# Second expert product of a routed feed-forward kernel: high and low weights side by side, one 512-column product into two halves of a PSUM bank, joined by VectorE

## The chip, the cores and the metric

The kernel runs on one core of one Trainium2 chip. The metric is the device time of one execution in microseconds (us), as the median of several runs; lower is better.

## What is computed

The reference has two parts. The first turns `x` (32 x 256 rows of 256) into `z`: each batch's rows are scaled by its condition vector, multiplied by a 256x256 weight and scaled again. The second is a mixture of 8 experts over the 8192 rows of `z`, of which each row takes its best two:

```python
route_w = softmax(z @ Wr + br); mask = the top two of 8
routed  = route_w * mask / sum
h       = relu(z @ W1[e] + b1[e])            # 256 -> 1024
expert  = h @ W2[e] + b2[e]                  # 1024 -> 256
out     = x + sum over e of routed[e] * expert[e]
```

All is float32. TensorE multiplies here in a reduced form of it (float32r in the code), so the kernel splits each operand into a high part (the value rounded to that form) and a low part (the rest), and adds three products: high by high, high by low, low by high.

## The kernel before

Up to about 128 us the kernel computes `z` and the routing, sorts the (row, expert) pairs into blocks of 384 rows that all belong to one expert, and writes index tables. `z` lies in device memory. The rest of the time is a loop over these blocks. With the inputs used there are 47 of them; block 0 is written out ahead of the loop ("fresh"), 46 are in it. The number is a value that each engine reads at run time.

One block `b`, whose 384 rows are Q = 3 tiles of 128:

- **GpSimd** gathers the block's rows of `z` from device memory into `z_row` (`gather`, L462) and, when the block before has its result, adds that result onto the output rows (`scatter_add`, L475).
- **TensorE** (`block_of_pe`, L1126) goes over HC = 8 chunks `c` of 128 hidden units. `first_product(b, c)` (L1099) is 6 products of 384 columns (2 halves of the input by 3 combinations, L1108 to L1110) into one of three banks `h_ps`. `second_product(b, c - 2)` (L1113) follows two chunks behind: for each of the 3 row tiles three products of 256 columns, L1121 to L1123, all into the first 256 columns of that tile's own bank `y_ps[q]`; the stationary operand is the hidden chunk (`h_hi` twice, then `h_lo`), the moving one the weights (`w_hi`, `w_lo`, `w_hi`). Over the 8 chunks they add up in the bank. The order of a block in the loop is thus: first products 0 and 1, the transposes of the next block's rows (`transpose_z`, L1084, six of 128x128), first product 2, second product 0, first 3, second 1, and so on to first 7, second 5, second 6, second 7.
- **ScalarE** (`block_of_act`, L598) applies bias and relu from `h_ps` into `h` (L605), rounds the weights into `w_hi` (L589), scales the bias row `b2_r` by each row's routing weight (L613), and rounds `z_hi` of the next block (L596).
- **VectorE** (`block_of_dve`, L952) rounds `h` into `h_hi` (L961), subtracts into `h_lo` (L963), makes `w_lo` (L920) and `z_lo` (L926), and at the start of each block's turn runs `y_of(b - 1)` (L937): three instructions `y = y_ps * r_cur + b2_r` (L943), one for each row tile.

The order on each engine is the order of the code; engines meet only by semaphores. Two of them matter at the start of a block. VectorE's program there reads:

```python
y_of(b - 1)                 # waits until the last second product of b-1 has ended
weights_of_block(b, fresh)  # r_cur <- r_next, waits for y of b-1
for c in range(HC):         # h_hi, h_lo of chunk c
```

and TensorE's second product of the new block begins with

```python
pe.wait_ge(s_hlo, b * HC + c + 1)
if c == 0 and not fresh:
    pe.wait_ge(s_y, b * Q)
```

So second product 0 of block `b` needs VectorE to have read the sums of block `b - 1` out of the banks and, in VectorE's order behind that, to have made `h_hi` and `h_lo` of chunk 0. Between the end of block `b - 1` and that point TensorE has first products 0, 1 and 2 and the six transposes.

Of the kernel before, what the change touches and what calls it, by code (L numbers as in the profile page):

```python
# [5 lines left out]
def bass_adaln_moe_ffn(  # L6
# [24 lines left out]
    f32 = mybir.dt.float32  # L31
    f32r = mybir.dt.float32r
    bf16 = mybir.dt.bfloat16
    i32 = mybir.dt.int32
    ALU = mybir.AluOpType
    ACT = mybir.ActivationFunctionType
# [3 lines left out]
    P = 128  # L40
    T, D = x.shape
# [7 lines left out]
    NQ = experts.shape[1]  # L49
    CQ = HC // NQ  # L50
    QW = experts.shape[3]
    W1Q = DC * CQ * P
    TOPK = 2
    Q = (out.shape[0] - T) // P
# [31 lines left out]
    with ctx:  # L86
        def sb(name, shape, dt, stack=ctx):
            return stack.enter_context(nc.sbuf_tensor(name, shape, dt))

        def sem(name):  # L90
            return ctx.enter_context(nc.semaphore(name))
# [13 lines left out]
        start = ExitStack()  # L105
# [5 lines left out]
        raw = [sb(f"raw{k}", [P, QW], f32) for k in range(NQ)]  # L111
# [67 lines left out]
        w_m = [sb(f"w_m{u}", [P, 2, DC, ZW], f32r, stage_a) for u in range(2)]  # L179
        stage_a.close()  # L180
        stage_b = ExitStack()
        w_hi = [sb(f"w_hi{k}", [P, QW], f32r, stage_b) for k in range(NQ)]
        w_lo = [sb(f"w_lo{k}", [P, QW], f32r, stage_b) for k in range(NQ)]
        stage_r = ExitStack()
        seen = sb("seen", [P, E * NT + 1], f32, stage_r)
        columns = sb("columns", [P, E * NT], f32, stage_r)
# [18 lines left out]
        z_hi = sb("z_hi", [P, DC, TB], f32r, stage_b)  # L205
        z_lo = sb("z_lo", [P, DC, TB], f32r, stage_b)
        y = sb("y", [P, Q, D], f32, stage_b)
        b2_r = sb("b2_r", [P, Q, D], f32, stage_b)
        r_next = sb("r_next", [P, Q], f32, stage_b)
        r_cur = sb("r_cur", [P, Q], f32, stage_b)  # L210
# [13 lines left out]
        y_ps = [bank[NHP + q] for q in range(Q)]  # L224
# [55 lines left out]
        s_whi = sem("s_whi")  # L280
# [5 lines left out]
        s_put = sem("s_put")  # L286
# [8 lines left out]
        s_hhi = sem("s_hhi")  # L295
        s_hlo = sem("s_hlo")
        s_h2 = sem("s_h2")
        s_y = sem("s_y")

        N_CONST = 17  # L300
# [4 lines left out]
        def back(c):  # L305

            return NHP if c >= NHP else c + 1 + (HC - 1 - c) % NHP
# [196 lines left out]
        def _(act):  # L504
# [80 lines left out]
            def weights_hi(b, k, e, fresh):  # L585
                act.wait_ge(s_raw[k], e * 16 + 16)
                if not fresh:
                    act.wait_ge(s_h2, (b - 1) * HC + (k + 1) * CQ)
                act.activation(w_hi[k][:], raw[k][:], ACT.Copy).then_inc(s_whi, 1)  # L589

            def z_hi_of(b, fresh):
                act.wait_ge(s_zt, b + 1)
# [5 lines left out]
            def block_of_act(b, fresh):  # L598
                e = expert_of(act, b)
                e_next = expert_of(act, b + 1)  # L600
                for c in range(HC):
                    act.wait_ge(s_h1, b * HC + c + 1)
                    if not (fresh and c < NHP):
                        act.wait_ge(s_hlo, b * HC + c + 1 - back(c))
                    act.activation(h[c % NHP][:], h_ps[c % NHP][:, 0:TB], ACT.Relu,  # L605
                                   bias=b1_all[:, ds(e, 1), c]).then_inc(s_relu, 1)
                    if c == 0:
                        weights_hi(b, 2, e, fresh)
                    if c == 1:

                        act.wait_ge(s_rcur, b + 1)
                        for q in range(Q):
                            act.activation(b2_r[:, q, :], b2_all[:, ds(e, 1), :].rearrange("p a d -> p (a d)"),  # L613
                                           ACT.Copy, scale=r_cur[:, q:q + 1]).then_inc(s_b2r, 1)
                    if c == 2:
                        weights_hi(b, 3, e, fresh)
                    if c == 4:
                        weights_hi(b + 1, 0, e_next, False)
                    if c == 5:
                        weights_hi(b + 1, 1, e_next, False)  # L620
                z_hi_of(b + 1, False)
# [10 lines left out]
        def _(dve):  # L632
# [18 lines left out]
            for c in range(DC):  # L651
                for u in range(2):
                    dve.tensor_tensor(out=w_m[u][:, 1, c, 0:D], in0=w_sb[:, c, :],
                                      in1=w_m[u][:, 0, c, 0:D].bitcast(f32), op=ALU.subtract).then_inc(s_w, 1)
# [11 lines left out]
                              in1=wr_sb[:].unsqueeze(2).to_broadcast([P, DC, B, E]), op=ALU.mult).then_inc(s_d, 1)  # L666
# [8 lines left out]
            for c in range(DC):  # L675
                dve.tensor_tensor(out=m_all[:, 1, c, :], in0=m_ps[c][:, 0:B * E],
                                  in1=m_all[:, 0, c, :].bitcast(f32), op=ALU.subtract).then_inc(s_w, 1)
# [117 lines left out]
            def e_major(a):  # L795
                return a[:, 0:E * NT].rearrange("p (e n) -> p e n", e=E)
# [19 lines left out]
            def signal(ins, s):  # L816
# [5 lines left out]
                                     in1=start_e.unsqueeze(2).to_broadcast([P, E, NT]), op=ALU.subtract), s_place)  # L822
# [7 lines left out]
                                     in1=steps[:].unsqueeze(1).to_broadcast([P, E, NJ]), op=ALU.is_gt), s_block)  # L830
# [14 lines left out]
                                     in1=nb_end[:].unsqueeze(1).to_broadcast([P, MAXB + 1, E]), op=ALU.is_ge), s_block)  # L845
# [14 lines left out]
            for k in range(NQ):  # L860
# [3 lines left out]
                                            scalar=float(Q), in1=e_major(col_i), op0=ALU.mult, op1=ALU.add), s_block)  # L864
# [8 lines left out]
            for half in range(2):  # L873
# [3 lines left out]
                                     op0=ALU.mult, op1=ALU.subtract).then_inc(s_negrow, 1)  # L877

            for k, is_mine in enumerate((first, second)):
                dve.tensor_tensor(out=hot[:, k, :, 0, :, 1], in0=is_mine[:],  # L880
                                  in1=over[:, k, :].unsqueeze(2).to_broadcast([P, NT, E]), op=ALU.mult).then_inc(s_hot, 1)
            signal(dve.scalar_tensor_tensor(out=row[:], in0=over[:], scalar=-float(P), in1=place[:],
                                            op0=ALU.mult, op1=ALU.add), s_place)
# [7 lines left out]
            for n, g in enumerate(DVE_GROUPS):  # L891
                if n >= HOT:
                    dve.wait_ge(s_part, DVE_GROUPS[n - HOT] + 1)
                dve.tensor_tensor(out=row_hot[n % HOT][:].rearrange("p t k r -> p k t r"),
                                  in0=iota_row[:].unsqueeze(1).unsqueeze(1).to_broadcast([P, TOPK, TG, P]),
                                  in1=row[:, :, g * TG:(g + 1) * TG].unsqueeze(3).to_broadcast([P, TOPK, TG, P]),
# [7 lines left out]
            for g in range(POOL_COLS, NTG):  # L904
# [5 lines left out]
                                          op0=ALU.is_equal, op1=ALU.mult), s_dec)  # L910
            dve.scalar_tensor_tensor(out=idx_all[:, 0:NSC], in0=free_id[:], scalar=-1.0, in1=table_ps[:, 0:NSC],
                                     op0=ALU.add, op1=ALU.add).then_inc(s_idx, 1)
# [4 lines left out]

            def weights_lo(b, k):
                dve.wait_ge(s_whi, b * NQ + k + 1)
                dve.tensor_tensor(out=w_lo[k][:], in0=raw[k][:], in1=w_hi[k][:].bitcast(f32),  # L920
                                  op=ALU.subtract).then_inc(s_wlo, 1)

            def z_lo_of(b):
# [13 lines left out]
            def y_of(b):  # L937

                dve.wait_ge(s_h2, (b + 1) * HC)
                dve.wait_ge(s_b2r, (b + 1) * Q)  # L940
                dve.wait_ge(s_put, (b + 1) * (16 * Q))
                for q in range(Q):
                    dve.scalar_tensor_tensor(out=y[:, q, :], in0=y_ps[q][:, 0:D], scalar=r_cur[:, q:q + 1],  # L943
                                             in1=b2_r[:, q, :], op0=ALU.mult, op1=ALU.add).then_inc(s_y, 1)

            def weights_of_block(b, fresh):
                dve.wait_ge(s_rnext, b + 1)
# [34 lines left out]
            with dve.Fori(1, n) as b:  # L982
                block_of_dve(b, False)
            y_of(last_of(dve))

        @block.tensor
        def _(pe):

            pe.wait_ge(s_ys, 3)
            for oc in range(DC):  # L990
                for c in range(DC):
                    ins = pe.matmul(d_ps[:, oc * B:(oc + 1) * B], w2_sb[:, c, oc * P:(oc + 1) * P], ys2[:, c, :],
                                    start=(c == 0), stop=(c == DC - 1))
# [97 lines left out]
            def w1(part, c, dc):  # L1091
                o = dc * CQ * P + (c % CQ) * P
                return part[c // CQ][:, o:o + P]

            def w2(part, c):
                o = W1Q + (c % CQ) * D
                return part[c // CQ][:, o:o + D]

            def first_product(b, c, fresh):  # L1099
                if c % CQ == 0:  # L1100
                    pe.wait_ge(s_wlo, (b + 1) * NQ + c // CQ + 1)
                if not (fresh and c < NHP):
                    pe.wait_ge(s_relu, b * HC + c + 1 - back(c))
                hp = h_ps[c % NHP][:, 0:TB]
                for dc in range(DC):
                    if c == 0:
                        pe.wait_ge(s_zlo, b * DC + dc + 1)
                    pe.matmul(hp, w1(w_hi, c, dc), z_hi[:, dc, :], start=(dc == 0), stop=False)  # L1108
                    pe.matmul(hp, w1(w_hi, c, dc), z_lo[:, dc, :], start=False, stop=False)  # L1109
                    ins = pe.matmul(hp, w1(w_lo, c, dc), z_hi[:, dc, :], start=False, stop=(dc == DC - 1))  # L1110
                ins.then_inc(s_h1, 1)

            def second_product(b, c, fresh):  # L1113
# [3 lines that stand above are left out]
                for q in range(Q):  # L1117
                    hi = h_hi[c % NHX][:, q * P:(q + 1) * P]
                    lo = h_lo[c % NHX][:, q * P:(q + 1) * P]
                    yp = y_ps[q][:, 0:D]  # L1120
                    pe.matmul(yp, hi, w2(w_hi, c), start=(c == 0), stop=False)  # L1121
                    pe.matmul(yp, hi, w2(w_lo, c), start=False, stop=False)  # L1122
                    ins = pe.matmul(yp, lo, w2(w_hi, c), start=False, stop=(c == HC - 1))  # L1123
                ins.then_inc(s_h2, 1)

# [62 lines left out]
```

## Time and profile before

| | |
|---|---|
| median of 3 runs | 988.41 us |
| the runs | 988.42, 987.13, 988.41 us |
| span of the profiled execution (first to last instruction) | 987.3 us |
| time of TensorE busy | 901.5 us (91%) |
| VectorE, ScalarE, GpSimd busy | 778.9, 552.5, 540.8 us |
| blocks of 384 rows | 47 |

The span of the profiled execution is 1.1 us under the median of the runs; no other time is reported for that execution. "Busy" of TensorE counts from the first start to the modelled end of overlapping products, so the duration of one matmul row (0.28 us) is longer than the distance to the next start (0.12 us); what a product costs in a stream is the distance between starts.

### The profile page before, as it was taken

What the parts mean: (1) busy time and instruction counts of PE and PEld (TensorE: products, weight loads), DVE (VectorE), ACT (ScalarE), POOL (GpSimd) and SP (SyncE); (2) the same over time, 40 slices, a digit from 0 to 9 for tenths busy, and PEclk for the clock granted to TensorE, in tenths of its full rate; (3) what the DMA queues carried; (4) which work ended last, traced back from release to release, by engine and by line L of the source; (5) the groups of instructions that cost most, each with busy time, mean ns of one, the idle gap of its engine ahead of it and who ended that gap; (6) DMA issues with size and microseconds to landing.
All of it is one profiled execution on the core that took longest, in us unless ns stands there. A gap on an engine that the chain in (4) does not pass through costs nothing.

```text
span 987.3 us, 21633 instructions
## 1 busy us (share of the span) xinstructions
PE 901.5 (91%) x6492; PEld 889.9 (90%) x6492; DVE 778.9 (79%) x1480; ACT 552.5 (56%) x950; POOL 540.8 (55%) x480
## 2 busy tenths in 40 slices
PE   5970259999999999999999999999999999999993
PEld 4970149999999999999999999999999999999993
DVE  3699737788887888878888888888888888888883
ACT  5850735565655656556565565555655556555561
POOL 5870834465564655646556465564655646556462
PEclk9995569999999999999999999999999999999997
DMA  7838752225233422342325223342343323523222
GB/s 245 313 129 302 235 193 49 43 43 139 37 48 87 85 50 41 55 123 43 54 36 130 48 43 54 77 89 48 43 87 87 47 49 43 140 33 47 49 42 22
DMA packets 47436, 87.13 MB, mean 88 GB/s; under 512 B 6592, under 2 KB 33760, under 8 KB 46656
## 3 DMA queue, kind: packets, MB, share of 16 engines
q0 software_dynamic: 27360, 38.36, 24.0%
q1 hardware_dynamic: 20064, 48.63, 14.5%
q8 instruction: 5, 0.08, 0.0%
q14 instruction: 7, 0.06, 0.0%
HBM read 59.00 MB, written 36.35 MB: 97 GB/s over the span
## 4 chain that ended last, share of the span: by engine, by line
PE 86%; issue 6%; POOL 2%; DVE 2%; DMA 2%; ACT 0%; DVEq 0%; POOLq 0%; SPq 0%; ACTq 0%
PE psum L1121 14%; PE psum L1123 13%; PE psum L1108 13%; PE psum L1109 13%; PE psum L1122 13%; PE psum L1110 13%; PE psum L1088 3%; POOL col_hot L453 1%; DMA x_buf<-in_xT 1%; PE psum L1016 1%; DMA z_row<-z_rows,idx_get 1%; PE psum L1017 1%; PE psum L1018 1%; POOL z_row L467 0%; POOL out L480 0%
## 5 line engine op out<-in xcount | busy, mean ns | idle before, releaser
L605 ACT ACTIVATE h<-psum,b_all 128x384 f32<-128x384 f32 x376 | 218.4, 581 | 326.8 <-PE psum L1110 254.9
L1123 PE MATMUL psum<-w_hi,h_lo 128*128 128x256 f32 x1128 | 317.7, 282 | 0.0
L1121 PE MATMUL psum<-w_hi,h_hi 128*128 128x256 f32 x1128 | 317.4, 281 | 0.0
L1122 PE MATMUL psum<-w_lo,h_hi 128*128 128x256 f32 x1128 | 317.3, 281 | 0.0
L480 POOL DMA_INDIRECT out<-y,idx_put x141 | 269.4, 1911 | 67.6 <-POOL idx_put L476 37.2
L1108 PE MATMUL psum<-z_hi,w_hi 128*128 128x384 f32 x752 | 259.7, 345 | 1.3 <-DVE z_lo L926 1.3
L1109 PE MATMUL psum<-z_lo,w_hi 128*128 128x384 f32 x752 | 255.1, 339 | 0.0
L1110 PE MATMUL psum<-z_hi,w_lo 128*128 128x384 f32 x752 | 254.7, 339 | 0.0
L920 DVE TENSOR_TENSOR w_lo<-raw,w_hi 128x1024 fp32r<-128x1024 f32 x190 | 233.0, 1227 | 26.7 <-ACT w_hi L589 26.7
L963 DVE TENSOR_TENSOR h_lo<-h,h_hi 128x384 fp32r<-128x384 f32 x376 | 210.0, 559 | 13.0
L467 POOL DMA_INDIRECT z_row<-z_rows,idx_get x144 | 178.3, 1238 | 69.4 <-POOL idx_get L463 38.3
L1123 PEld LDWEIGHTS psum<-w_hi,h_lo 128*128 128x128 f32 x1128 | 213.8, 190 | 0.0
L1121 PEld LDWEIGHTS psum<-w_hi,h_hi 128*128 128x128 f32 x1128 | 213.1, 189 | 0.2 <-DVE h_lo L963 0.2
L1122 PEld LDWEIGHTS psum<-w_lo,h_hi 128*128 128x128 f32 x1128 | 212.8, 189 | 0.0
L589 ACT ACTIVATE w_hi<-raw 128x1024 fp32r<-128x1024 f32 x190 | 200.1, 1053 | 21.9 <-PE psum L1123 21.1
L961 DVE CAST h_hi<-h 128x384 fp32r<-128x384 f32 x376 | 153.9, 409 | 69.0 <-ACT h L605 67.3
L1108 PEld LDWEIGHTS psum<-z_hi,w_hi 128*128 128x128 f32 x752 | 143.3, 191 | 1.6 <-issue 1.6
L1109 PEld LDWEIGHTS psum<-z_lo,w_hi 128*128 128x128 f32 x752 | 143.3, 191 | 0.0
L1110 PEld LDWEIGHTS psum<-z_hi,w_lo 128*128 128x128 f32 x752 | 141.8, 189 | 0.0
L476 POOL COPY idx_put<-idx_all 128x3 int32 x47 | 8.7, 185 | 230.2 <-DVE y L943 230.2
L943 DVE SCALAR_TENSOR_TENSOR y<-psum,r_cur,b_r 128x256 f32<-128x256 f32 x141 | 59.5, 477 | 37.9 <-PE psum L1123 37.9
L613 ACT ACTIVATE b_r<-b_all,r_cur 128x256 f32 x141 | 61.2, 503 | 0.0
(144 smaller groups left out, 653.7 us busy)
## 6 DMA issues: line engine op xcount, KB each, us to landing
raw<-in_experts SPq DMA_DIRECT2D x32, 512.0 KB, 3.9
z_rows<-z_all SPq DMA_DIRECT2D x4, 2112.0 KB, 14.8
x_buf<-in_xT SPq DMA_DIRECT2D x16, 512.0 KB, 7.7
d_rep<-d_rows SPq DMA_DIRECT2D x4, 1056.0 KB, 9.7
z_row<-z_rows,idx_get POOLq DMA_INDIRECT x144, 2.8
out<-y,idx_put POOLq DMA_INDIRECT x141, 3.9
b_all<-in_b SPq DMA_DIRECT2D x1, 1024.0 KB, 9.0
z_rows<-zero SPq DMA_DIRECT2D x3, 132.0 KB, 15.1
```

Source lines behind the costliest of these rows:

```text
L467: pool.indirect_dma_start(out=z_row[:, q, :], out_offset=None, in_=z_rows, in_offset=bass.IndirectOffsetOnAxis(ap=idx_get[:, q:q + 1], axi ...
L480: pool.indirect_dma_start(out=out, out_offset=bass.IndirectOffsetOnAxis(ap=idx_put[:, q:q + 1], axis=0), in_=y[:, q, :], in_offset=None, c ...
L589: act.activation(w_hi[k][:], raw[k][:], ACT.Copy).then_inc(s_whi, 1)
L605: act.activation(h[c % NHP][:], h_ps[c % NHP][:, 0:TB], ACT.Relu, bias=b1_all[:, ds(e, 1), c]).then_inc(s_relu, 1)
L920: dve.tensor_tensor(out=w_lo[k][:], in0=raw[k][:], in1=w_hi[k][:].bitcast(f32), op=ALU.subtract).then_inc(s_wlo, 1)
L963: dve.tensor_tensor(out=h_lo[i][:], in0=h[c % NHP][:], in1=h_hi[i][:].bitcast(f32), op=ALU.subtract).then_inc(s_hlo, 1)
L1108: pe.matmul(hp, w1(w_hi, c, dc), z_hi[:, dc, :], start=(dc == 0), stop=False)
L1109: pe.matmul(hp, w1(w_hi, c, dc), z_lo[:, dc, :], start=False, stop=False)
L1110: ins = pe.matmul(hp, w1(w_lo, c, dc), z_hi[:, dc, :], start=False, stop=(dc == DC - 1))
L1121: pe.matmul(yp, hi, w2(w_hi, c), start=(c == 0), stop=False)
L1122: pe.matmul(yp, hi, w2(w_lo, c), start=False, stop=False)
L1123: ins = pe.matmul(yp, lo, w2(w_hi, c), start=False, stop=(c == HC - 1))
```

## The change

The tiles `w_hi[k]` and `w_lo[k]` become the two halves of one tile `w_both[k]`. In the second product the two products with `h_hi` as stationary operand become one: it moves 512 columns (256 of the high weights, then 256 of the low ones) and writes both halves of the bank. The product with `h_lo` stays as it is and goes into the first half. After the last chunk the first half holds high by high plus low by high, the second half high by low. VectorE joins them: three instructions first form `y_low = second half * r_cur + b2_r`, then three form `y = first half * r_cur + y_low`.

```diff
-        w_hi = [sb(f"w_hi{k}", [P, QW], f32r, stage_b) for k in range(NQ)]
-        w_lo = [sb(f"w_lo{k}", [P, QW], f32r, stage_b) for k in range(NQ)]
+        w_both = [sb(f"w_both{k}", [P, 2, QW], f32r, stage_b) for k in range(NQ)]
+        w_hi = [w_both[k][:, 0, :] for k in range(NQ)]
+        w_lo = [w_both[k][:, 1, :] for k in range(NQ)]
...
+        y_low = sb("y_low", [P, Q, D], f32, stage_b)
...
                 dve.wait_ge(s_h2, (b + 1) * HC)
                 dve.wait_ge(s_b2r, (b + 1) * Q)
-                dve.wait_ge(s_put, (b + 1) * (16 * Q))
                 for q in range(Q):
+                    dve.scalar_tensor_tensor(out=y_low[:, q, :], in0=y_ps[q][:, D:2 * D], scalar=r_cur[:, q:q + 1],
+                                             in1=b2_r[:, q, :], op0=ALU.mult, op1=ALU.add).then_inc(s_ylow, 1)
+                for q in range(Q):
+                    if q == 0:
+                        dve.wait_ge(s_put, (b + 1) * (16 * Q))
+                    dve.wait_ge(s_ylow, b * Q + q + 1)
                     dve.scalar_tensor_tensor(out=y[:, q, :], in0=y_ps[q][:, 0:D], scalar=r_cur[:, q:q + 1],
-                                             in1=b2_r[:, q, :], op0=ALU.mult, op1=ALU.add).then_inc(s_y, 1)
+                                             in1=y_low[:, q, :], op0=ALU.mult, op1=ALU.add).then_inc(s_y, 1)
...
+            def w2_both(c):
+                o = W1Q + (c % CQ) * D
+                return w_both[c // CQ][:, :, o:o + D]
...
                     yp = y_ps[q][:, 0:D]
-                    pe.matmul(yp, hi, w2(w_hi, c), start=(c == 0), stop=False)
-                    pe.matmul(yp, hi, w2(w_lo, c), start=False, stop=False)
+                    pe.matmul(y_ps[q].rearrange("p (a d) -> p a d", a=2), hi, w2_both(c), start=(c == 0), stop=False)
                     ins = pe.matmul(yp, lo, w2(w_hi, c), start=False, stop=(c == HC - 1))
```

TensorE's queue in a block of the loop, second product 0 (the shape is that of the moving operand, the weights), before:

```order
L1121 MATMUL psum<-w_hi,h_hi 128x256 [waits s_hlo]
L1122 MATMUL psum<-w_lo,h_hi 128x256
L1123 MATMUL psum<-w_hi,h_lo 128x256
L1121 MATMUL psum<-w_hi,h_hi 128x256
L1122 MATMUL psum<-w_lo,h_hi 128x256
L1123 MATMUL psum<-w_hi,h_lo 128x256
```

and with the change:

```order
L1133 MATMUL psum<-w_both,h_hi 128x512 [waits s_hlo]
L1134 MATMUL psum<-w_both,h_lo 128x256
L1133 MATMUL psum<-w_both,h_hi 128x512
L1134 MATMUL psum<-w_both,h_lo 128x256
L1133 MATMUL psum<-w_both,h_hi 128x512
L1134 MATMUL psum<-w_both,h_lo 128x256
```

Three products of 256 columns have become one of 512 and one of 256; the place of the second product between the first products and its wait are unmoved.

VectorE's queue at the start of a block of the loop, from the result of the block before to the first chunk's `h_lo`, before:

```order
L940 REGISTER_ALU [waits s_h2]
L941 REGISTER_ALU [waits s_b2r]
L943 SCALAR_TENSOR_TENSOR y<-psum,r_cur,b_r 128x256 [waits s_put]
L943 SCALAR_TENSOR_TENSOR y<-psum,r_cur,b_r 128x256 x2
L947 REGISTER_ALU
L950 COPY r_cur<-r_next 128x3 [waits s_y,s_rnext]
L958 REGISTER_ALU
L960 REGISTER_ALU [waits s_relu]
L961 CAST h_hi<-h 128x384 [waits s_h2]
L963 TENSOR_TENSOR h_lo<-h,h_hi 128x384 [waits s_hhi]
```

and with the change (from the wait ahead of the first `y` on; the three `y_low` instructions, L945, and a register instruction stand ahead of these rows):

```order
L950 ISA [waits s_put]
L951 SCALAR_TENSOR_TENSOR y<-psum,r_cur,y_low 128x256 [waits s_ylow]
L950 REGISTER_ALU
L951 SCALAR_TENSOR_TENSOR y<-psum,r_cur,y_low 128x256 [waits s_ylow]
L950 REGISTER_ALU
L951 SCALAR_TENSOR_TENSOR y<-psum,r_cur,y_low 128x256 [waits s_ylow]
L955 REGISTER_ALU
L958 COPY r_cur<-r_next 128x3 [waits s_y,s_rnext]
L966 REGISTER_ALU
L968 REGISTER_ALU [waits s_relu]
L969 CAST h_hi<-h 128x384 [waits s_h2]
L971 TENSOR_TENSOR h_lo<-h,h_hi 128x384 [waits s_hhi]
```

Three more instructions of 128x256 stand ahead of the copy of the routing weights and so ahead of `h_hi` and `h_lo` of chunk 0.

## Rows read from the trace of the kernel before

**Rows 1.** The page: busy time, granted clock by slice, the chain.
```profile
span 987.3 us, 21633 instructions
PE 901.5 (91%) x6492; PEld 889.9 (90%) x6492; DVE 778.9 (79%) x1480; ACT 552.5 (56%) x950; POOL 540.8 (55%) x480
PEclk9995569999999999999999999999999999999997
PE 86%; issue 6%; POOL 2%; DVE 2%; DMA 2%; ACT 0%; DVEq 0%; POOLq 0%; SPq 0%; ACTq 0%
```

**Rows 2.** Windows: stretch: us, busy PE, PEld, DVE, ACT, POOL, granted clock, DMA.
```profile
161.00:970.00 809.00, 808.62 (x5773) 807.04 (x5774) 666.33 (x1236) 472.51 (x781) 450.87 (x363) 1.00 0.34 63
512.39:530.04 17.65, 17.65 (x128) 17.61 (x127) 14.55 (x27) 10.30 (x17) 9.91 (x8) 1.00 0.46 104
```

**Rows 3.** Groups by line, from the page.
```profile
L1121 PE MATMUL psum<-w_hi,h_hi 128*128 128x256 f32 x1128 | 317.4, 281 | 0.0
L943 DVE SCALAR_TENSOR_TENSOR y<-psum,r_cur,b_r 128x256 f32<-128x256 f32 x141 | 59.5, 477 | 37.9 <-PE psum L1123 37.9
```

**Rows 4.** Timeline of TensorE (start, us): 256 columns, then 384, transposes.
```profile
509.16 0.28 PE L1121 MATMUL psum<-w_hi,h_hi 128*128 128x256 f32 x1
...
512.27 0.28 PE L1123 MATMUL psum<-w_hi,h_lo 128*128 128x256 f32 x1
512.39 0.34 PE L1108 MATMUL psum<-z_hi,w_hi 128*128 128x384 f32 x1
...
514.50 0.82 PE L1088 MATMUL psum<-ident,z_row 128*128 128x128 f32 x6
...
516.22 0.28 PE L1121 MATMUL psum<-w_hi,h_hi 128*128 128x256 f32 x1
```

**Rows 5.** Timeline of TensorE in the first stage, products of 264 columns.
```profile
31.00 0.36 PE L1016 MATMUL psum<-w_m,x_hi 128*128 128x264 f32 x1 [1.64 <-POOL w_m L438]
31.20 0.28 PE L1017 MATMUL psum<-w_m,x_hi 128*128 128x264 f32 x1
...
35.48 0.28 PE L1016 MATMUL psum<-w_m,x_hi 128*128 128x264 f32 x1
```

**Rows 6.** Timeline of VectorE at the start of that block.
```profile
512.77 1.26 DVE L943 SCALAR_TENSOR_TENSOR y<-psum,r_cur,b_r 128x256 f32<-128x256 f32 x3 [0.81 <-PE psum L1123]
514.14 0.17 DVE L950 COPY r_cur<-r_next 128x3 f32<-128x3 f32 x1
514.52 0.36 DVE L961 CAST h_hi<-h 128x384 fp32r<-128x384 f32 x1 [0.21 <-ACT h L605]
514.91 0.56 DVE L963 TENSOR_TENSOR h_lo<-h,h_hi 128x384 fp32r<-128x384 f32 x1
...
521.29 0.15 DVE L935 COPY r_next<-z_row 128x3 f32 x1
521.37 0.46 DVE L961 CAST h_hi<-h 128x384 fp32r<-128x384 f32 x1
```

**Rows 7.** Timeline of ScalarE, relu of chunk 0 in that block.
```profile
513.82 0.58 ACT L605 ACTIVATE h<-psum,b_all 128x384 f32<-128x384 f32 x1 [3.02 <-PE psum L1110]
```

**Rows 8.** Timelines: VectorE's z_lo, then TensorE's start that waited for it.
```profile
137.41 1.02 DVE L926 TENSOR_TENSOR z_lo<-psum,z_hi 128x384 fp32r<-128x384 f32 x2 [1.83 <-ACT z_hi L596]
138.11 0.66 PE L1108 MATMUL psum<-z_hi,w_hi 128*128 128x384 f32 x1 [1.26 <-DVE z_lo L926]
```

**Rows 9.** Timelines: block 1's transposes; the last results and their scatter.
```profile
161.38 0.87 PE L1088 MATMUL psum<-ident,z_row 128*128 128x128 f32 x6 [0.75 <-DMA z_row<-z_rows,idx_get]
971.75 1.27 DVE L943 SCALAR_TENSOR_TENSOR y<-psum,r_cur,b_r 128x256 f32<-128x256 f32 x3 [0.80 <-PE psum L1123]
973.27 0.19 POOL L476 COPY idx_put<-idx_all 128x3 int32 x1 [10.26 <-DVE y L943]
```

**Rows 10.** Timeline of GpSimd, the last gather for the next block.
```profile
526.07 0.98 POOL L467 DMA_INDIRECT z_row<-z_rows,idx_get  x1 [0.30 <-issue]
```

More of the change, by code:

```diff
@@ L297, in bass_adaln_moe_ffn @@
         s_h2 = sem("s_h2")
+        s_ylow = sem("s_ylow")
         s_y = sem("s_y")
@@ L588, in weights_hi @@
                     act.wait_ge(s_h2, (b - 1) * HC + (k + 1) * CQ)
-                act.activation(w_hi[k][:], raw[k][:], ACT.Copy).then_inc(s_whi, 1)
+                act.activation(w_hi[k], raw[k][:], ACT.Copy).then_inc(s_whi, 1)
             def z_hi_of(b, fresh):
@@ L919, in weights_lo @@
                 dve.wait_ge(s_whi, b * NQ + k + 1)
-                dve.tensor_tensor(out=w_lo[k][:], in0=raw[k][:], in1=w_hi[k][:].bitcast(f32),
+                dve.tensor_tensor(out=w_lo[k], in0=raw[k][:], in1=w_hi[k].bitcast(f32),
                                   op=ALU.subtract).then_inc(s_wlo, 1)
```

## The prediction

> **What bounds the kernel now.** I read the page first. TensorE is busy 91% of the span and makes 86% of the chain that ended last [rows 1]. The windows then show where: in the loop TensorE works 808.62 of 809.00 us, and one block takes 17.65 us, every bit of it TensorE, at granted clock 1.00, the upper level of 2.4 GHz [rows 2]. VectorE is busy 14.55 us of that block, so it is not the bound by its sum, but it has only 3.1 us of idle time in it. So two questions decide: what does TensorE save for each product that is merged, and does the added VectorE work stay beside TensorE's?
>
> **What a merged pair saves.** The mean of a matmul row (281 ns [rows 3]) holds overlap, so I take distances between starts. From the first to the last of the 27 products of 256 columns that end a block there are 26 distances in 512.27 - 509.16 = 3.11 us: 119.6 ns each. The 12 products of 384 columns behind them take 514.50 - 512.39 = 2.11 us: 175.8 ns each [rows 4]. Between the two sizes 128 columns cost 56.2 ns, or 0.439 ns a column, which leaves 7 ns that do not depend on the columns. Within a block groups of 256 columns stand a little closer, near 118.3 ns, which by the same line leaves 3.3 ns; 264 columns in the first stage take (35.48 - 31.20) / 35 = 122.3 ns [rows 5], which fits the line between. I take 5.4 ns. Only this fixed part is saved when two products of 256 become one of 512: the columns that stream are the same, 768 for each row tile and chunk before and after. The weight loads that go away were hidden beside the streams. There are 1128 such pairs, as many as rows of L1121 [rows 3]: 1128 x 5.4 ns = **6.1 us saved**. The least is 1128 x 3.3 = 3.7 us. The most, if all that 256 columns cost above 256 / 2.4 GHz = 106.7 ns were fixed (12.3 ns), is 13.9 us; 384 columns with 15.8 ns above their 160 ns speak against that. What reading the weights in two pieces 4 KB apart costs isn't in the trace; the pieces are long, I take nothing, and keep a few ns a pair (5 us in all) for the upper end of the range.
>
> A rule to weigh here: the Trainium skill, TensorE: Matmul & The Clock Gate, section Back-to-back issue gap, gives N / 2.4 + 2.5 ns for a warm product alone, by which a pair saves 2.5 ns, 2.8 us in all. The rows stand above that rule at both sizes (119.6 against 109.2 ns, 175.8 against 162.5). The same section also gives 131 ns for a product of 512 columns in a stream of loads and products, by which some 120 us would go; the trace rules that out with 175.8 ns for 384 columns.
>
> **What VectorE does at the start of a block.** This is the step that matters most. The last product of a block starts at 512.27 [rows 4]. VectorE starts `y` at 512.77; three instructions take 1.26 us, and with 0.477 us for one [rows 3] their starts are (1.26 - 0.477) / 2 = 0.39 us apart. The copy of `r_cur` follows 0.11 us after their end, at 514.14; `h_hi` of chunk 0 starts at 514.52, `h_lo` 0.39 us later, ending at 515.47 [rows 6]. TensorE starts second product 0 at 516.22 [rows 4], without a gap. The path has 0.75 us to spare, and part of that is needed for the signal.
>
> The change puts three more instructions of the same shape, also reading a bank, into this path. Six end at 512.77 + 5 x 0.39 + 0.477 = 515.20. The wait of each `y` for its `y_low` costs nothing, since that one started three places before. `r_cur` starts at 515.31. How soon `h_hi` follows is open: before, it came 0.38 us behind `r_cur`, but relu of chunk 0 ended at 514.40 [rows 7], and may have held it. The upper bound is 0.38 us; the lower 0.08 us, as `h_hi` follows the copy of `r_next` [rows 6]. Between them I take the middle, 0.23 us: register instructions stand between, and the copy waits for `y`, so VectorE can't have run ahead of it. `h_lo` then ends at 515.31 + 0.23 + 0.39 + 0.56 = 516.49 (516.34 to 516.64).
>
> From the end of a VectorE instruction to TensorE's start the only wait in the trace of that kind took 0.14 us: the first half of `z_lo` began at 137.41, takes 0.56 us by the like `h_lo`, and TensorE began at 138.11 [rows 8]. And a product after a stop costs 0.08 us more than one in a stream: 0.20 us to the next start instead of 0.12 [rows 5]. Second product 0 starts at 516.63 instead of 516.22, 0.41 us late, and with the restart a block loses **0.49 us** (0.34 to 0.64). TensorE can't make it up, since it has no idle time anywhere in the block; a delay there delays the next block's start, and the same path starts anew from there.
>
> It strikes blocks 2 to 46, 45 of them. Block 0 has no result ahead of it, and in block 1 TensorE waits 0.75 us for a gather anyway [rows 9], which covers it. 45 x 0.49 = **22.1 us lost** (15.3 to 28.8).
>
> **The rest.** VectorE is late by about 0.97 us behind that path, less the 0.49 us by which TensorE is late too; its sum grows to 14.55 + 3 x 0.39 = 15.7 us of about 18, and chunk 1's `h_lo` is needed a whole second and first product later (1.07 + 1.05 us). I cost that at nothing; were it not covered, it would show as a second wait in each block. The scatter on GpSimd starts 1.17 us later, and the gather behind it; its last instruction ends at 527.05 [rows 10], and TensorE wants the rows at 514.50 + 17.65 = 532.15, so that is nothing too. ScalarE needs `r_cur` only after relu of chunk 1. At the very end the last three `y` come 3 x 0.39 = **1.2 us later**, all exposed, for the scatter waits for them [rows 9]. Tiles that lie elsewhere in memory cost nothing.
>
> **Sum:** -6.1 + 22.1 + 1.2 = +17.2 us. Against the profiled execution's span of 987.3 us, 1.1 us under the median, that gives 1004.5 us; carried to the median, 988.4 + 17.2 = **1005.6 us**. With all terms at their best: -13.9 + 15.3 + 1.2 = +2.6, 991.0 us. At their worst: -3.7 + 28.8 + 1.2 + 5 = +31, 1019.7 us.
>
> **The rivals.**
> - *The wide product streams at the clock* (5%), the one on the faster side: 512 / 2.4 = 213.3 ns against 2 x 119.6, a saving of 25.9 ns a pair, 29.2 us. With the smallest stall, -29.2 + 15.3 + 1.2 = -12.7 us, 975.7 us. It needs more than (22.1 + 1.2) / 1128 = 20.7 ns a pair to win over my stall (14.6 ns over the smallest one). For it: the excess over the clock has no named cause. Against: that excess grows with the columns, 12.9 ns at 256 and 15.8 ns at 384.
> - *The cover holds* (5%): VectorE's path has more room than I read, and TensorE doesn't wait. -6.1 + 1.2 = -4.9 us, 983.5 us. It needs `h_lo` at about 516.08, so that no more than 0.61 us is added to the path; three instructions at 0.39 us are 1.17 us, and only the 0.12 us that `h_hi` stood behind relu, and up to 0.18 us more, can be won back.
> - *VectorE drains* (5%): the added instructions don't overlap as the old three do, for their waits, and take 0.477 us each or more: 3 x 0.087 = 0.26 us more a block, +11.7 us, 1017.3 us. The Trainium skill, VectorE: DVE Perf Modes, section The DRAIN you can't avoid, says that the next operation starts only when the pipe is empty; the three `y` of rows 6 do overlap by 0.08 us.
> - *No gain at all* (4%): the wide product costs what two cost, and the change only adds: +23.3 us, 1011.7 us.
> - *Small stall and large saving meet* (3%): within 0.2%.
>
> **How the numbers follow.** My forecast has 78%, at 1005.6 us. Slower are also draining and no gain: 87%. Faster are the first two rivals: 10%. Within 0.2% (2 us, about what a measurement of this kernel can tell from no change): 3%. The range takes in the bounds of the unknown terms and stops there: **990 to 1018 us**.
>
> **What would show each step.** The start distance of the 512-column product: 230 to 235 ns; 226 or 213 would mean the bound or the first rival. TensorE's waits would list second product 0 waiting for VectorE's `h_lo` some 45 times, 0.3 to 0.7 us each; nothing there would make the prediction wrong. The block should take 17.65 + 0.49 - 0.13 = 18.0 us, VectorE's idle before `h_hi` of chunk 0 should be gone, and VectorE's busy time should rise by 141 x 0.39 = 55 us.

## The result, and the profile after

The changed kernel takes 1001.4 us (median of 4 runs, 1000.53 to 1002.12) where the kernel before takes 988.27 us (median of 4 runs, one more than in the table above). The ratio is 1.0136, 95% interval 1.0121 to 1.015: slower by 13.1 us of the medians. The forecast was 1005.6 us within 990 to 1018 us. The profiled execution took 1002.12 us with a span of 1000.3 us.

The page of the changed kernel, first its busy times and chain, then groups (line, engine, operation, count, busy us, mean ns, idle before):

```profile
span 1000.3 us, 19658 instructions
PE 907.8 (91%) x5363; PEld 833.8 (83%) x5364; DVE 814.7 (81%) x1621; ACT 552.2 (55%) x950; POOL 509.6 (51%) x480
...
PE 68%; DVE 13%; issue 12%; POOL 2%; DMA 2%; DVEq 1%; ACT 0%; POOLq 0%; SPq 0%; ACTq 0%
...
L1133 PE MATMUL psum<-w_both,h_hi 128*128 128x512 f32 x1128 | 411.6, 397 | 6.2
...
L1133 PEld LDWEIGHTS psum<-w_both,h_hi 128*128 128x128 f32 x1128 | 211.5, 188 | 57.3 <-issue 20.2
```

The chain that ended last was 86% TensorE and 2% VectorE [rows 1]; now VectorE makes 13% of it: a second engine has come onto the path. The last row says where. Ahead of the weight loads of L1133, the wide product, TensorE's loads stood idle; the list of waits counts those that stopped the engine:

```profile
PEld psum L1133 <- issue: 20.2, 45, 0.4
```

45 times, one for each block from 2 to 46. The profile names no releaser ("issue"), so the releaser has to be found by the times. TensorE's timeline (start, duration) around one start of a block:

```profile
498.42 0.39 PE L1133 MATMUL psum<-w_both,h_hi 128*128 128x512 f32 x1
498.65 0.28 PE L1134 MATMUL psum<-w_both,h_lo 128*128 128x256 f32 x1
...
498.99 0.28 PE L1134 MATMUL psum<-w_both,h_lo 128*128 128x256 f32 x1
499.11 0.34 PE L1120 MATMUL psum<-z_hi,w_both 128*128 128x384 f32 x1
...
502.77 0.33 PE L1122 MATMUL psum<-z_hi,w_both 128*128 128x384 f32 x1
503.24 0.49 PE L1133 MATMUL psum<-w_both,h_hi 128*128 128x512 f32 x1
503.57 0.28 PE L1134 MATMUL psum<-w_both,h_lo 128*128 128x256 f32 x1
```

A product of 384 columns is followed by the next start 0.176 us later [rows 4], so second product 0 could have started at 502.95. It starts at 503.24, 0.29 us late, and the next start follows 0.33 us behind it where a wide product in the stream needs 0.23 us (498.42 to 498.65): 0.10 us for the restart. VectorE's timeline beside it (the row of the third `y_low` is left out):

```profile
499.40 0.88 DVE L945 SCALAR_TENSOR_TENSOR y_low<-psum,r_cur,b_r 128x256 f32<-128x256 f32 x2 [0.63 <-PE psum L1134]
...
500.59 1.26 DVE L951 SCALAR_TENSOR_TENSOR y<-psum,r_cur,y_low 128x256 f32<-128x256 f32 x3
501.95 0.17 DVE L958 COPY r_cur<-r_next 128x3 f32<-128x3 f32 x1
502.15 0.36 DVE L969 CAST h_hi<-h 128x384 fp32r<-128x384 f32 x1
502.55 0.56 DVE L971 TENSOR_TENSOR h_lo<-h,h_hi 128x384 fp32r<-128x384 f32 x1
```

There is no idle time between them any more (before, `h_hi` stood 0.21 us behind an idle gap [rows 6]). `h_lo` ends at 503.11 and TensorE starts 0.13 us later. The other blocks look the same: over all 45 the distance from the end of `h_lo` to second product 0 is 0.134 to 0.135 us.

How long a block takes, from the starts of the transposes (L1096) at 214.29 and 913.69, 39 blocks apart: 699.40 / 39 = 17.93 us, against 17.65 us [rows 2].

### The profile page after: what moved, and what is told of

It is laid out like the page before. It is cut to its first block, busy times and chain, and to the rows that moved or that the text cites. A ratio compares the mean times of both kernels' runs of the same rounds, so it can differ in the third digit from the quotient of the medians.

```text
span 1000.3 us, 19658 instructions
## 1 busy us (share of the span) xinstructions
PE 907.8 (91%) x5363; PEld 833.8 (83%) x5364; DVE 814.7 (81%) x1621; ACT 552.2 (55%) x950; POOL 509.6 (51%) x480
## 4 chain that ended last, share of the span: by engine, by line
PE 68%; DVE 13%; issue 12%; POOL 2%; DMA 2%; DVEq 1%; ACT 0%; POOLq 0%; SPq 0%; ACTq 0%
PE psum L1133 27%; PE psum L1134 13%; PE psum L1120 9%; PE psum L1121 8%; PE psum L1122 8%; DVE y L951 5%; DVE h_lo L971 3%; DVE y_low L945 2%; DVE h_hi L969 2%; POOL col_hot L456 1%; DMA x_buf<-in_xT 1%; PE psum L1024 1%; DMA z_row<-z_rows,idx_get 1%; PE psum L1026 0%; PE psum L1025 0%
## 5 line engine op out<-in xcount | busy, mean ns | idle before, releaser
L1133 PE MATMUL psum<-w_both,h_hi 128*128 128x512 f32 x1128 | 411.6, 397 | 6.2
L1134 PE MATMUL psum<-w_both,h_lo 128*128 128x256 f32 x1128 | 317.1, 281 | 0.0
L1120 PE MATMUL psum<-z_hi,w_both 128*128 128x384 f32 x752 | 261.7, 348 | 1.3 <-DVE z_lo L929 1.3
L1133 PEld LDWEIGHTS psum<-w_both,h_hi 128*128 128x128 f32 x1128 | 211.5, 188 | 57.3 <-issue 20.2
L1121 PE MATMUL psum<-z_lo,w_both 128*128 128x384 f32 x752 | 255.2, 339 | 0.0
L1122 PE MATMUL psum<-z_hi,w_both 128*128 128x384 f32 x752 | 254.6, 339 | 0.0
L923 DVE TENSOR_TENSOR w_both<-raw,w_both 128x1024 fp32r<-128x1024 f32 x190 | 232.2, 1223 | 26.0 <-ACT w_both L592 26.0
L1134 PEld LDWEIGHTS psum<-w_both,h_lo 128*128 128x128 f32 x1128 | 212.5, 188 | 0.0
L592 ACT ACTIVATE w_both<-raw 128x1024 fp32r<-128x1024 f32 x190 | 200.0, 1053 | 21.3 <-PE psum L1134 20.5
L1120 PEld LDWEIGHTS psum<-z_hi,w_both 128*128 128x128 f32 x752 | 141.9, 189 | 13.4 <-issue 1.6
L1121 PEld LDWEIGHTS psum<-z_lo,w_both 128*128 128x128 f32 x752 | 142.5, 189 | 0.0
L1122 PEld LDWEIGHTS psum<-z_hi,w_both 128*128 128x128 f32 x752 | 142.0, 189 | 0.0
L945 DVE SCALAR_TENSOR_TENSOR y_low<-psum,r_cur,b_r 128x256 f32<-128x256 f32 x141 | 59.6, 477 | 29.5 <-PE psum L1134 29.5
```

The costliest lines, as they stand in the source:

```text
L592: act.activation(w_hi[k], raw[k][:], ACT.Copy).then_inc(s_whi, 1)
L923: dve.tensor_tensor(out=w_lo[k], in0=raw[k][:], in1=w_hi[k].bitcast(f32), op=ALU.subtract).then_inc(s_wlo, 1)
L1133: pe.matmul(y_ps[q].rearrange("p (a d) -> p a d", a=2), hi, w2_both(c), start=(c == 0), stop=False)
```

## The experiments

Each was timed against the kernel before on the same chip, not all on one chip; ratios are to the kernel before.

### Wide products without the join

```diff
-                for q in range(Q):
-                    dve.scalar_tensor_tensor(out=y_low[:, q, :], ...
+                dve.wait_ge(s_put, (b + 1) * (16 * Q))
...
-                    dve.wait_ge(s_ylow, b * Q + q + 1)
...
-                                             in1=y_low[:, q, :], ...
+                                             in1=b2_r[:, q, :], ...
```

> The change with its wide products, but with VectorE's three old instructions alone: the second half of the bank (high by low) is left out of the result. Theory (the three added VectorE instructions make TensorE wait at each block's start, the wide product saves 5.8 ns a pair): no wait of second product 0 for h_lo, 512-column products 231 to 233 ns apart from the next, a block of 17.65 - 0.14 = 17.51 us, 988.3 - 1128 x 5.8 ns = 981.8 us. Rival (the wide products themselves cost the time, for their reads in two pieces or their writes into a whole bank): stays near the changed kernel's 1001 us.

982.75 us, ratio 0.9943 (0.9929 to 0.9956). TensorE's busy time in a window of the loop (columns as in [rows 2]):

```profile
165.00:960.00 795.00, 795.00 (x4626) 747.27 (x4625) 659.22 (x1224) 466.02 (x770) 446.10 (x362) 1.00 0.33 64
```

795.00 of 795.00 us: no wait. The wide products are not what costs the time; alone they save 5.2 us (987.90 - 982.75, the kernel before on that chip). The transposes of 40 blocks lie 915.13 - 213.80 = 701.33 us apart, 17.533 us a block against 17.653 us before ((902.87 - 214.39) / 39 there). The difference is 0.120 us for 24 pairs, **5.0 ns a pair**, less than the 5.8 ns expected.

### The join without wide products

```diff
-                    pe.matmul(y_ps[q].rearrange("p (a d) -> p a d", a=2), hi, w2_both(c), start=(c == 0), stop=False)
+                    pe.matmul(yp, hi, w2(w_hi, c), start=(c == 0), stop=False)
+                    pe.matmul(yp, hi, w2(w_lo, c), start=False, stop=False)
...
-                    dve.scalar_tensor_tensor(out=y_low[:, q, :], in0=y_ps[q][:, D:2 * D], ...
+                    dve.scalar_tensor_tensor(out=y_low[:, q, :], in0=y_ps[q][:, 0:D], ...
```

> The narrow products of the kernel before, with VectorE's six instructions at the end of a block; both threes read the first half, so the expert sum is counted twice. Theory: the wait of 0.3 us and the restart of 0.1 us stay, 45 times, and nothing is saved on TensorE: 988.3 + 45 x 0.40 + 1.2 = 1007.5 us. Rival (the wide products cost the time): about 989.5 us, the tail alone.

1006.79 us, ratio 1.0189 (1.0175 to 1.0203). The wait is there with the old narrow products, 45 times again:

```profile
PEld psum L1133 <- issue: 20.5, 45, 0.5
```

A block takes (901.63 - 215.52) / 38 = 18.056 us, 0.403 us more than before. The two halves of the change, each alone, thus are -0.120 and +0.403 us a block; together 17.653 + 0.283 = 17.936, and the changed kernel's block is 17.933 us. They add up, to within 0.003 us.

### Two joins instead of three

```diff
-                for q in range(Q):
+                for q in range(2):
                     dve.scalar_tensor_tensor(out=y_low[:, q, :], ...
...
-                    dve.wait_ge(s_ylow, b * Q + q + 1)
+                    if q < 2:
+                        dve.wait_ge(s_ylow, b * 2 + q + 1)
...
-                                             in1=y_low[:, q, :], ...
+                                             in1=(y_low if q < 2 else b2_r)[:, q, :], ...
```

> The changed kernel with two y_low instructions instead of three; the third row tile leaves out its high-by-low half. Theory (a path with a threshold): h_lo of chunk 0 ends 0.39 us earlier than in the changed kernel, 0.22 us ahead of what TensorE needs less 0.13 us for the signal, so there is no wait at all: 1001.4 - 45 x 0.40 - 0.4 = 983.0 us, not the two thirds of the loss (1001.4 - 6 = 995 us) that the rival gives, by which each added instruction costs its share.

982.52 us, ratio 0.9944 (0.993 to 0.9957): the same as with no added instruction at all. VectorE's `h_lo` of chunk 0, and then TensorE's second product 0:

```profile
513.34 0.56 DVE L972 TENSOR_TENSOR h_lo<-h,h_hi 128x384 fp32r<-128x384 f32 x1
```

```profile
514.13 0.40 PE L1134 MATMUL psum<-w_both,h_hi 128*128 128x512 f32 x1
```

`h_lo` ends at 513.90, and TensorE starts, without a gap, 0.23 us later. It needs 0.13 us for the signal, so two added instructions leave 0.10 us to spare, and the third (0.39 us) goes over the edge by 0.29 us. Two are free, the third costs 45 x 0.40 = 18 us. A share for each added instruction, as the rival had it, is ruled out.

The room in the path was thus 2 x 0.39 + 0.10 = 0.88 us, more than the trace of the kernel before offers at first sight, 0.75 us less 0.13 us for the signal, or 0.62 us. Two things made it larger. `h_hi` had been held back by relu and stood 0.38 us behind `r_cur` [rows 6]; once the path grew it followed after 0.20 us, which gives 0.18 us. And VectorE started 0.09 us earlier, for a reason that the experiment on the scatter's wait shows below. 0.62 + 0.18 + 0.09 = 0.89 us.

### The copy of the routing weights off the path

```diff
             def block_of_dve(b, fresh):
                 if not fresh:
                     y_of(b - 1)
-                weights_of_block(b, fresh)
                 for c in range(HC):
...
+                    if c == 0:
+                        weights_of_block(b, fresh)
```

The new call stands behind `h_lo` of chunk 0. On the changed kernel, and as a control on the kernel before:

> The changed kernel with the copy of the routing weights (r_cur <- r_next) moved behind h_lo of chunk 0, off the path that TensorE waits for. Theory (that path of VectorE alone sets the wait): h_hi follows y after 0.0 to 0.1 us instead of 0.30 us, the wait of 0.30 us shrinks to 0 to 0.1 us and the restart of 0.1 us goes where it vanishes; 1001.4 - 45 x (0.25 to 0.39) = 984 to 990 us. Rival (the wait is set by y itself, by the release of the banks, not by h_lo): 1001 us, unchanged.

> The kernel before with e6's edit alone (copy of the routing weights behind h_lo of chunk 0). Theory: TensorE has no wait in the loop of the kernel before, so a shorter path on VectorE gives nothing: 988.3 us within 1 us, and e6's gain is all given-back wait. Rival (the edit is worth something by itself): under 986 us.

The changed kernel so edited takes **983.36 us**, ratio 0.9953 (0.994 to 0.9966), under the kernel before and 0.6 us under the range expected. Its chain that ended last is 86% TensorE and 2% VectorE again. The control takes 988.03 us, ratio 0.9999 (0.999 to 1.0008). The rival that the release of the banks by `y` sets the wait falls: the last `y` ends 2.86 us behind the start of the block's last product in both (511.51 - 508.65 here, 501.85 - 498.99 in the changed kernel), and the wait is gone. VectorE's timeline:

```profile
509.06 1.27 DVE L945 SCALAR_TENSOR_TENSOR y_low<-psum,r_cur,b_r 128x256 f32<-128x256 f32 x3 [0.63 <-PE psum L1135]
510.25 1.26 DVE L951 SCALAR_TENSOR_TENSOR y<-psum,r_cur,y_low 128x256 f32<-128x256 f32 x3
511.42 0.35 DVE L968 CAST h_hi<-h 128x384 fp32r<-128x384 f32 x1
511.81 0.56 DVE L970 TENSOR_TENSOR h_lo<-h,h_hi 128x384 fp32r<-128x384 f32 x1
512.28 0.16 DVE L958 COPY r_cur<-r_next 128x3 f32<-128x3 f32 x1
```

and TensorE's second product 0:

```profile
512.61 0.39 PE L1134 MATMUL psum<-w_both,h_hi 128*128 128x512 f32 x1
```

From the start of the last `y` group to `h_hi` it was 502.15 - 500.59 = 1.56 us and is 511.42 - 510.25 = 1.17 us. A copy of 3 numbers per partition had taken 0.39 us of the path: it waited for the last `y` to end, 0.10 us, and was followed by `h_hi` 0.20 us later; without it `h_hi` also overlaps the end of `y`. `h_lo` ends at 512.37, 0.24 us ahead of the product.

### The wait for the scatter put back

```diff
                 dve.wait_ge(s_b2r, (b + 1) * Q)
+                dve.wait_ge(s_put, (b + 1) * (16 * Q))
                 for q in range(Q):
                     dve.scalar_tensor_tensor(out=y_low[:, q, :], ...
...
-                    if q == 0:
-                        dve.wait_ge(s_put, (b + 1) * (16 * Q))
```

> The changed kernel with the wait for the scatter (s_put) moved back ahead of the first y_low, where the kernel before had it. Theory (that wait stands as one more step between the end of the last product and VectorE's first instruction, so the change shortened this by 0.09 us without meaning to): y_low starts 0.50 us behind the last product's start instead of 0.41, TensorE waits 0.09 us more in each of 45 blocks, 1001.4 + 4 = 1005.4 us. Rival (the earlier start has to do with the wide product): 0.41 us and 1001.4 us as in the changed kernel.

1005.29 us, ratio 1.017 (1.0157 to 1.0184). The last product of a block starts at 500.93:

```profile
500.93 0.28 PE L1133 MATMUL psum<-w_both,h_lo 128*128 128x256 f32 x1
```

```profile
501.43 1.27 DVE L946 SCALAR_TENSOR_TENSOR y_low<-psum,r_cur,b_r 128x256 f32<-128x256 f32 x3 [0.72 <-PE psum L1133]
```

0.50 us from one to the other, as in the kernel before, where it was 512.27 to 512.77; the changed kernel has 498.99 to 499.40, 0.41 us. A block takes (917.55 - 214.90) / 39 = 18.017 us against 17.933 us. One more wait in front of VectorE's first instruction, though long fulfilled (GpSimd's last scatter instruction of the block before ends at 490.82 in the changed kernel, 8.6 us ahead), costs 0.09 us where the engine is released by another wait ahead of it, and over 45 blocks that is 4 us of the kernel's time.

### The second product three chunks behind

```diff
-    LAG = 2
+    LAG = 3
```

> The changed kernel, with the second product three chunks behind the first instead of two (LAG = 3), so that TensorE has four first products, 1.05 us more, before second product 0. Theory: h_lo of chunk 0 ends 3.9 us after the block's start and is needed at 4.9 us; no wait is left, 1001.4 - 45 x 0.40 = 983.4 us, under the kernel before. Rival (VectorE is late in the rest of the block too, or TensorE's saving is not real): 990 us or more, with new waits of ScalarE or TensorE.

> The kernel before with LAG = 3 alone. Theory: TensorE had no wait to lose, so 988.3 us, within 1 us. Rival (the later second product is itself worth something): under 986 us, and e3's gain would be partly that.

Both missed, by the same amount: 1020.27 us on the changed kernel, ratio 1.0327 (1.0313 to 1.0341), and 1020.28 us on the kernel before, ratio 1.0321 (1.0307 to 1.0335). Two of the longest waits of the first:

```profile
ACT h L608 <- PE psum L1122: 245.8, 96, 4.1
ACT w_both L592 <- PE psum L1134: 139.7, 94, 2.6
```

ScalarE's wait for TensorE ahead of `w_hi` was 21 us in 47 waits before; it is now 139.7 us in 94. With the larger lag second product 3 comes behind first product 6, and ScalarE, which waits for it at chunk 5 before it may overwrite the weights, holds back relu of chunks 6 and 7 behind that wait. I had looked at the start of the block only. Moving that rounding one chunk later on both engines:

```diff
-                    if c == 4:
+                    if c == 5:
                         weights_hi(b + 1, 0, e_next, False)
-                    if c == 5:
+                    if c == 6:
                         weights_hi(b + 1, 1, e_next, False)
```

(and the same for `weights_lo` on VectorE)

> e3 once more (LAG = 3 on the changed kernel), with the next block's weights (w_hi and w_lo of quarters 0 and 1) rounded after chunks 5 and 6 instead of 4 and 5, on ScalarE and VectorE. Theory of e3's miss (ScalarE waits at chunk 5 for second product 3, which LAG = 3 puts behind first product 6, and relu of chunks 6 and 7 queue behind that wait): ScalarE's long waits at w_hi go, TensorE has no wait left, 983 us. Rival (the bank or buffer counts don't bear a lag of 3): stays above 1000 us.

995.47 us, ratio 1.0074 (1.0062 to 1.0087). ScalarE's wait ahead of `w_hi` is back to what it was:

```profile
ACT w_both L592 <- PE psum L1134: 20.5, 47, 0.4
```

The cause of the miss on the changed kernel is shown by this, for 25 us came back, but not all of it: "no wait left" was wrong. (The kernel before with the larger lag lost as much; the remedy was not tried on it.) What is left stands one step further on, at first product 4 (VectorE first, then TensorE):

```profile
500.35 1.22 DVE L923 TENSOR_TENSOR w_both<-raw,w_both 128x1024 fp32r<-128x1024 f32 x1
```

```profile
501.42 0.28 PE L1134 MATMUL psum<-w_both,h_lo 128*128 128x256 f32 x1
501.70 0.44 PE L1120 MATMUL psum<-z_hi,w_both 128*128 128x384 f32 x1
```

`w_lo` of quarter 2 ends at 501.57, and first product 4, which could have started at 501.54, starts 0.13 us behind it. With the copy of the routing weights taken off the path as well:

> e9 with e6's edit added. Theory of what is left in e9 (first product 4 waits 0.16 us plus a restart of 0.1 us for w_lo of quarter 2, which VectorE ends 0.6 us behind what TensorE would need with a lag of 3): that w_lo ends 0.2 to 0.3 us earlier, the wait goes, 995.5 - 12 = 983.5 us, no better than e6. Rival (e9's rest has another cause): 993 us or more.

982.93 us, ratio 0.9948 (0.9935 to 0.9962), as expected; TensorE is busy 795.00 of 795.00 us of the loop. It is no better than the one-line edit above (983.36 us), where TensorE is busy all of that stretch too.

### The weights read in one piece

The experiment without the join once more, with the edit below (the product writes the bank as `y_ps[q]`, the same 512 columns):

```diff
-                return w_both[c // CQ][:, :, o:o + D]
+                return w_both[c // CQ][:].rearrange("p a w -> p (a w)")[:, o:o + 2 * D]
```

> e1 with the wide product's weights read as one run of 512 columns instead of two runs of 256 that lie 4 KB apart; the second half of the bank then holds other products and is left out of the result. Theory (two runs cost nothing): the same distances and the same time as e1, 982.8 us within 1 us. Rival (each break costs some ns): 2 to 5 us less than e1.

982.32 us, ratio 0.994 (0.9927 to 0.9954), against 982.75 us with two pieces. The intervals lie on each other, and a block takes 17.533 us in both ((914.37 - 213.04) / 40 here): two pieces 4 KB apart cost nothing that can be measured here.

## Why the prediction was right, and which of its terms were off

**The saving.** Predicted 5.4 ns a pair, 6.1 us; measured 5.0 ns, 1128 x 5.0 = 5.6 us. The part that doesn't depend on the columns, 3.3 to 7 ns by the row sizes of one trace, held the right price, and 5.4 ns was a middle of it; the bound of 12.3 ns (all the excess over the clock) was far off. The distance of the wide product, 498.65 - 498.42 = 0.23 us, fits the 230 to 235 ns forecast better than 213 ns. By the rule of the Trainium skill, TensorE: Matmul & The Clock Gate, section Back-to-back issue gap, it would have been 2.5 ns a pair; the measurement gives twice that. The 131 ns which that section has for a wide product in a stream don't occur here.

**The place and the mechanism.** Right: TensorE waits at second product 0, 45 times, for `h_lo` of chunk 0, and in blocks 2 to 46 for nothing else; the join alone makes the wait and the wide products alone don't.

**The size of the wait.** Predicted 0.49 us a block, measured 0.40 us (17.933 - 17.533). Its parts: six instructions and the start of `r_cur` behind them took 501.95 - 499.40 = 2.55 us (2.54 forecast); `r_cur` to `h_hi` 0.20 us (0.23 forecast, the middle between bounds of 0.08 and 0.38, so that it came so near is in part luck); the signal 0.13 us (0.14); the restart 0.10 us (0.08). These four nearly cancel. The step that missed is the start of the chain: I kept the 0.50 us from the last product to VectorE's first instruction, and the change moved the scatter's wait behind the `y_low`, which made it 0.41 us. The order of VectorE's queue stood in front of me with that wait moved, and I priced it at nothing. It is worth 45 x 0.09 = 4 us (3.9 us when the wait was put back), which is nearly all of the 4.2 us between the forecast and the result.

**The tail.** Predicted 1.2 us. From the start of the last product to GpSimd's first instruction of the last scatter it was 973.27 - 971.25 = 2.02 us [rows 9] and is 986.30 - 983.19 = 3.11 us, 1.1 us more: three `y_low`, less the 0.09 us. Before, then with the change:

```profile
971.25 0.28 PE L1123 MATMUL psum<-w_hi,h_lo 128*128 128x256 f32 x1
```

```profile
983.19 0.28 PE L1134 MATMUL psum<-w_both,h_lo 128*128 128x256 f32 x1
986.30 0.19 POOL L479 COPY idx_put<-idx_all 128x3 int32 x1 [11.27 <-DVE y L951]
```

**Sum.** 45 x 0.40 = 18.0, less 5.6, plus 1.1 for the tail: +13.5 us; measured +13.1 us. The rest stands ahead of block 2: in the two profiled executions the transposes in block 1 start at 160.88 us with the change and at 161.38 before [rows 9].

**Slips in the working.** Two figures of the prediction don't follow from its own rows, and nothing was lost by them. Its worst case, 1019.7 us, lies above the range that is said to take in all bounds. And VectorE behind the path is late by 516.49 - 515.47 = 1.02 us by the prediction's own times, not 0.97; measured from the last product's start it is 4.12 against 3.20 us, 0.92 us. That this would make no second wait in a block held: the list has the 45 alone.

**VectorE's busy time** rose by 814.7 - 778.9 = 36 us, not 55 us. The added instructions are as long as forecast (0.477 us), but `h_hi` fell from 409 to 366 ns in the mean, 376 x 43 ns = 16 us. In the kernel before, `h_hi` of chunk 1 took 0.69 us while GpSimd's scatter was in its first instruction; in the changed kernel both moved and it takes 0.35 us. The shorter `h_hi` goes with the join and not with the wide products (366 ns in the experiment with the join alone, 410 ns in the one without it). TensorE doesn't wait for it in either; whether the scatter is the cause was not tried.

**The rivals.** Streaming at the clock and "no gain at all" fell with the first experiment, "the cover holds" with the waits. Draining fell too: the trace shows the three `y` behind their waits at 1.26 us together, as long as the old three. The Trainium skill, VectorE: DVE Perf Modes, section The DRAIN you can't avoid, says that the next operation starts when the pipe is empty, and adds that one that is not held starts earlier. The trace agrees with the addition: each of the three starts 0.39 us behind the one before, which takes 0.47 us. The prediction weighed the first half of that alone.

## What to carry to other kernels

Two products of 256 columns that share a stationary operand cost only 5 ns more here than one of 512: merging them saves little and has to be paid from what it adds elsewhere. Before adding work to an engine that is "only" 80% busy, find the one place where the bound engine meets it and subtract times there. Take the slack as it will be with the added work, less the signal: a wait on a third engine inside the path (here for relu) hides behind the new work, and a wait that the change moves counts too. By the rows of the kernel before alone the room was 0.62 us; it turned out to be 0.88 us. Compare it with the added work as a whole: below it the work is free (two instructions, 0.78 us), above it every block pays (three, 1.17 us), with a restart on top. And if the path is over by little, look in it for what needn't be there: here a copy of three numbers, 0.39 us of the path, whose move turned 13 us lost into 5 us won.

## What the runs showed of the hardware

- A wait that is already fulfilled, placed between the wait that releases VectorE and its first instruction, took 0.09 us each time (0.50 us instead of 0.41 us).
- A copy of 128x3 that waits for the instruction before it took 0.39 us of the path on VectorE, more than twice its own duration of 0.17 us; the same copy behind an instruction that it doesn't wait for started 0.09 us before that one ended (512.28 against 512.37).
- A product after a stop cost TensorE 0.10 us beyond the stop itself, at granted clock 1.00 (0.33 us to the next start instead of 0.23 us).
- From the end of a VectorE instruction to the start of the TensorE product that waited for it took 0.13 us in each of 45 blocks.
